# Scatter stage of a GNN kernel: VectorE's long two-input instructions cut into pieces or replaced by compares with column scalars

## The edit

The turned one-hot is no longer made of two comparisons of the source id but of one: prep also writes each edge's node group (source id divided by 25) to DRAM, it is loaded as `tile_hi`, and VectorE compares it with a column scalar, in 3 pieces of 9 tiles. `same` becomes 27 compares with a column scalar, one for each tile. The scan is cut into pieces of 8 features. The gate's argument is one multiply-add for each tile, 27 of 128 x 64, with the gate laid out by tile instead of by feature. `rows` is made in 9 pieces of 3 tiles. One load of 27 x 128 halves on 125 partitions is added per chunk, and two small VectorE instructions and one store to prep.

```diff
--- before.py
+++ after.py
@@ -41,6 +41,7 @@
 TROWS = -(-(N + 1 + P) // P) * P
 RW = 2 * D + 1
 GR = 3
+PIECE = 9
 NG = TC // GR
 PICKED = 10
 HALVED = PICKED // 2
@@ -382,6 +383,7 @@
     scan_rows = nc.dram_tensor("scan_rows", [EP, 2 * D], F32).ap()
     h_rows = nc.dram_tensor("h_rows", [N + 1, D], F32).ap()
     by_tile = nc.dram_tensor("by_tile", [T, P], F16).ap()
+    hi_by_tile = nc.dram_tensor("hi_by_tile", [T, P], F16).ap()
 
     with top:
         sb, _ = tiles(top, "all")
@@ -447,6 +449,8 @@
             zero = sb("zero", [P, TROWS * RW // P])
             src_turned = sb("src_turned", [P, T], I32)
             src_half = sb("src_half", [P, T], F16)
+            src_tenth = sb("src_tenth", [P, T])
+            hi_half = sb("hi_half", [P, T], F16)
             head = sb("head", [P, D + 1])
             ps_deg = ps("ps_deg", [P, 512])
             ps_misc = ps("ps_misc", [P, 2, 512])
@@ -487,10 +491,12 @@
                     sp.dma_start(xc_rows[N:N + 1, :], zero[0:1, 0:D + 1]).then_inc(xc_stored, 16)
                     sp.wait_ge(xc_ready, 2)
                     sp.dma_start(nodes(xc_rows[0:N, :]), xc[:].rearrange("b a d -> b (a d)")).then_inc(xc_stored, 16)
-                    sp.wait_ge(half_ready, 1)
+                    sp.wait_ge(half_ready, 2)
                     sp.dma_start(by_tile.rearrange("t p -> (t p)").rearrange("(q k) -> q k", k=T),
                                  src_half[:]).then_inc(half_put, 16)
-                    sp.wait_ge(half_put, 16)
+                    sp.dma_start(hi_by_tile.rearrange("t p -> (t p)").rearrange("(q k) -> q k", k=T),
+                                 hi_half[:]).then_inc(half_put, 16)
+                    sp.wait_ge(half_put, 32)
                     sp.wait_ge(head_got, 16)
                     sp.wait_ge(placed, 16 * NA)
                     sp.dma_start(first_rows[0:EP, :].rearrange("(p t) d -> p (t d)", t=T)[:, 0:D + 1],
@@ -543,6 +549,8 @@
                     link(v.tensor_tensor(curv_part[:, 2, :], curv_rest[:], curv_part[:, 1, :], ALU.subtract))
                     dve.wait_ge(turned_loaded, 16)
                     v.tensor_scalar(src_half[:], src_turned[:], float(CENTRE), None, ALU.subtract).then_inc(half_ready, 1)
+                    link(v.tensor_scalar(src_tenth[:], src_turned[:], 1.0 / NA, 0.5 / NA - 0.5, ALU.mult, ALU.add))
+                    v.tensor_scalar(hi_half[:], src_tenth[:], ROUND, ROUND, ALU.add, ALU.subtract).then_inc(half_ready, 1)
 
                     dve.wait_ge(loaded, 32)
                     for i, full, hi, lo in ((0, src_f, None, src_lo[:]), (1, dst_f, dst_hi[:], dst_lo[:])):
@@ -661,15 +669,15 @@
             w_curv = sb("w_curv", [P, D])
             b_curv = sb("b_curv", [P, D])
             diff = sb("diff", [P, TC])
-            gate = sb("gate", [P, D, TC])
+            gate = sb("gate", [P, TC, D])
             rows = sb("rows", [P, 2, TC, RW])
             sums = sb("sums", [P, 2, TC, RW])
             tile_src = sb("tile_src", [P, TC, P], F16)
             same = sb("same", [P, 2, TC, P])
+            tile_hi = sb("tile_hi", [NB, TC, P], F16)
             before = sb("before", [P, TC, P], BF16)
             turned_hot = sb("turned_hot", [NB, TC, P], BF16)
             hot_lo = sb("hot_lo", [P, TC, NA], BF16)
-            next_id = sb("next_id", [NB, 1])
             picked = sb("picked", [P, TC, NA])
             curv_src = sb("curv_src", [P, 2, TC])
             dup = sb("dup", [P, 2, TC])
@@ -707,6 +715,8 @@
                         for k in range(2):
                             c = g * 2 + k
                             sp.wait_ge(same_made, c + 1)
+                            sp.dma_start(tile_hi[:], bc(hi_by_tile[bass.ds(c * TC, TC), :].unsqueeze(0), [NB, TC, P])
+                                         ).then_inc(tile_loaded, 16)
                             sp.dma_start(tile_src[:], bc(by_tile[bass.ds(c * TC, TC), :].unsqueeze(0), [P, TC, P])
                                          ).then_inc(tile_loaded, 16)
                             sp.wait_ge(fill_turned, c + 1)
@@ -757,26 +767,26 @@
                     dve.sem_inc(fill_scanned, 1)
                     dve.sem_inc(sent[0], 1)
                     link(v.tensor_scalar(spare[:], lane[:], float(N + 1), None, ALU.add))
-                    link(v.tensor_scalar(next_id[:], node_id[:, 0:1], float(NA), None, ALU.add))
                     link(v.memset(rows[:, :, :, 2 * D:RW], 1.0))
                     link(v.memset(fill_out[:], 0.0))
 
                     def find(c, link):
 
-                        dve.wait_ge(tile_loaded, c * 16 + 16)
-                        link(v.tensor_scalar(before[0:NB, :, :], tile_src[0:NB, :, :], next_id[:, 0:1], None, ALU.is_ge))
-                        v.scalar_tensor_tensor(out=turned_hot[:], in0=tile_src[0:NB, :, :], scalar=node_id[:, 0:1],
-                                               in1=before[0:NB, :, :], op0=ALU.is_ge, op1=ALU.subtract
-                                               ).then_inc(hot_ready, 1)
+                        dve.wait_ge(tile_loaded, c * 32 + 32)
+                        for t0, n in pieces(TC, PIECE):
+                            ins = v.tensor_scalar(turned_hot[:, t0:t0 + n, :], tile_hi[:, t0:t0 + n, :], lane[0:NB, :],
+                                                  None, ALU.is_equal)
+                        ins.then_inc(hot_ready, 1)
                         link(v.tensor_tensor(hot_lo[:], bc(count_h[:, 0:NA].unsqueeze(1), [P, TC, NA]),
                                              bc(src_lo[:, bass.ds(c * TC, TC)].unsqueeze(2), [P, TC, NA]), ALU.is_equal))
 
                     def compare(c, k):
 
                         dve.wait_ge(same_free, c + 1)
-                        v.tensor_tensor(same[:, k, :, :], tile_src[:],
-                                        bc(src_c[:, bass.ds(c * TC, TC)].unsqueeze(2), [P, TC, P]),
-                                        ALU.is_equal).then_inc(same_made, 1)
+                        for i in range(TC):
+                            ins = v.tensor_scalar(same[:, k, i, :], tile_src[:, i, :], src_c[:, bass.ds(c * TC + i, 1)],
+                                                  None, ALU.is_equal)
+                        ins.then_inc(same_made, 1)
 
                     def count(c, k, link):
 
@@ -809,25 +819,29 @@
                         dve.wait_ge(fill_masked, c + 1)
                         dve.wait_ge(fill_turned, c + 3)
                         link(v.tensor_copy(in3[:, :, 0:1], out3[:, :, TC:W1]))
-                        v.tensor_tensor_scan(fill_out[:], fill_keep[:], fill_in[:], 0.0, ALU.mult,
-                                             ALU.add).then_inc(fill_scanned, 1)
+                        for f0, n in pieces(CF, 8):
+                            at = slice(f0 * W1, (f0 + n) * W1)
+                            ins = v.tensor_tensor_scan(fill_out[:, at], fill_keep[:, at], fill_in[:, at], 0.0, ALU.mult,
+                                                       ALU.add)
+                        ins.then_inc(fill_scanned, 1)
                         dve.wait_ge(fill_scanned, c + 2)
                         dve.wait_ge(index_ready, c + 1)
                         link(v.tensor_tensor(diff[:], curv_src[:, k, :], out3[:, D, 1:W1], ALU.subtract))
                         link(v.scalar_tensor_tensor(out=diff[:], in0=diff[:], scalar=-1.0, in1=diff[:], op0=ALU.mult,
                                                     op1=ALU.max))
-                        v.tensor_tensor(gate[:], bc(diff[:].unsqueeze(1), [P, D, TC]),
-                                        bc(w_curv[:].unsqueeze(2), [P, D, TC]), ALU.mult).then_inc(rows_made, 1)
-                        dve.wait_ge(rows_made, c * 2 + 1)
-                        v.tensor_tensor(gate[:], gate[:], bc(b_curv[:].unsqueeze(2), [P, D, TC]),
-                                        ALU.add).then_inc(arg_ready, 1)
+                        for i in range(TC):
+                            ins = v.scalar_tensor_tensor(out=gate[:, i, :], in0=w_curv[:], scalar=diff[:, i:i + 1],
+                                                         in1=b_curv[:], op0=ALU.mult, op1=ALU.add)
+                        ins.then_inc(arg_ready, 1)
 
                     def gated(c, k):
                         dve.wait_ge(gate_ready, c + 1)
                         dve.wait_ge(same_free, c + 1)
-                        v.tensor_tensor(rows[:, k, :, 0:D].rearrange("p t f -> p f t"), gate[:], out3[:, 0:D, 1:W1],
-                                        ALU.mult).then_inc(rows_made, 1)
-                        dve.wait_ge(rows_made, c * 2 + 2)
+                        for t0, n in pieces(TC, GR):
+                            ins = v.tensor_tensor(rows[:, k, t0:t0 + n, 0:D], gate[:, t0:t0 + n, :],
+                                                  out3[:, 0:D, 1 + t0:1 + t0 + n].rearrange("p f t -> p t f"), ALU.mult)
+                        ins.then_inc(rows_made, 1)
+                        dve.wait_ge(rows_made, c + 1)
 
```

(4 more changed lines are left out.)

## The computation

```python
# layer 0: row = src, col = dst (edges are sorted by dst)
cdiff = jnp.abs(curvature[row] - curvature[col])[:, None]
gate = jax.nn.sigmoid(cdiff * W_curv[:, 0] + b_curv)
msg = x[col] * gate
summed = jax.ops.segment_sum(msg, row, num_segments=N)
cnt = jax.ops.segment_sum(jnp.ones((msg.shape[0], 1), msg.dtype), row, num_segments=N)
# layer 1
sums = jax.ops.segment_sum(edge_attr, src, num_segments=n_nodes)
```

## Baseline

| what | value |
|---|---|
| time, median of 3 runs | 7308.1 us |
| the profiled execution: its own time, span | 7301.09 us, 7299.2 us |
| VectorE, L768 turned one-hot, two inputs, 125x3456 | 3817 ns, 30 times |
| VectorE, L777 `same`, two inputs, 128x3456 | 3758 ns, 30 times |
| VectorE, L812 scan, two inputs, 128x1820 | 3949 ns, 30 times |
| VectorE, L819 and L822, gate argument, two inputs, 128x1728 | 1957 ns each, 30 times each |
| VectorE, L828 `rows`, two inputs, 128x1728 | 3246 ns, 30 times |
| VectorE idle before L804 (the row indices), ended by GpSimd | 861.1 us of the stage |
| window 300 to 2060 us: busy VectorE, GpSimd | 831.50 us, 1521.60 us |

### Its profile

The page is one execution under the profiler, slowest core; times in us unless marked ns, Lnnn a source line. Parts: engine busy times, 40 slices in busy tenths (PEclk is TensorE's granted clock), DMA queues, the critical chain, the costliest instruction groups (busy, mean ns, idle before and its releaser), DMA issues. The chain is left out here.

```text
span 7299.2 us, 150569 instructions
## 1 busy us (share of the span) xinstructions
PE 4793.8 (66%) x58704; PEld 4070.9 (56%) x58704; DVE 5171.2 (71%) x8224; ACT 2626.3 (36%) x1616; POOL 5097.2 (70%) x4185
## 2 busy tenths in 40 slices
PE   4211111111104999889987999699979998599885
PEld 4211111111104777667776777577757776488884
DVE  7544444444414999789996999699979997666663
ACT  0111111111101555445553555355544554133331
POOL 3588888888840777667775777577757776177773
PEclk9655555555555999889997999799979998687875
DMA  6344444445431333323332333233323333033330
GB/s 254 75 73 73 73 73 73 73 73 73 59 71 40 108 117 117 104 84 118 118 112 73 119 117 117 65 118 120 120 85 101 119 119 106 21 78 78 78 77 26
DMA packets 435493, 674.91 MB, mean 92 GB/s; under 512 B 214817, under 2 KB 320189, under 8 KB 413619
## 3 DMA queue, kind: packets, MB, share of 16 engines
q0 software_dynamic: 232128, 183.26, 16.7%
q10 hardware_dynamic: 25920, 291.97, 10.0%
q1 hardware_dynamic: 177348, 198.40, 9.4%
HBM read 276.99 MB, written 396.14 MB: 92 GB/s over the span
## 5 line engine op out<-in xcount | busy, mean ns | idle before, releaser
L230 POOL DMA_INDIRECT sage_edges_got<-h_rows,all_index x2550 | 2632.7, 1032 | 1159.7 <-issue 1152.3
L280 PE MATMUL sage_edges_ps_feat<-sage_edges_hots,all_parts 125*64 125x320 bf16 x45000 | 3123.4, 300 | 141.9 <-DVE sage_edges_hots L252 141.3
L280 PEld LDWEIGHTS sage_edges_ps_feat<-sage_edges_hots,all_parts 125*64 125x64 bf16 x45000 | 2531.7, 110 | 710.8 <-DVE sage_edges_hots L252 193.0
L252 DVE TENSOR_SCALAR sage_edges_hots<-all_picked_src,all_node_id 125x1280 bf16<-125x1280 f16 x3750 | 1886.6, 566 | 132.2 <-PE sage_edges_ps_feat L280 71.0
L909 POOL DMA_INDIRECT table<-scatter_sums,scatter_to_row x810 | 1564.3, 1931 | 302.0 <-issue 179.6
L864 PE MATMUL scatter_ps_pick<-all_curv_part,scatter_turned_hot 125*128 125x25 bf16 x2430 | 70.1, 182 | 1275.3 <-DVE scatter_turned_hot L768 1275.3
L230 POOL DMA_INDIRECT last_edges_got<-h_rows,all_index x630 | 608.7, 966 | 327.4 <-issue 327.4
L864 PEld LDWEIGHTS scatter_ps_pick<-all_curv_part,scatter_turned_hot 125*128 125x128 bf16 x2430 | 67.2, 104 | 1280.9 <-DVE scatter_turned_hot L768 1280.9
L1121 ACT ACTIVATE sage_edges_both<-sage_run_max 128x1728 f32<-128x1728 f32 x150 | 498.2, 3321 | 681.8 <-DVE sage_run_max L1153 664.5
L1124 ACT ACTIVATE sage_edges_both<-sage_run_sum 128x1728 f32<-128x1728 f32 x150 | 496.1, 3307 | 495.0 <-DVE sage_run_sum L1153 495.0
L804 DVE TENSOR_TENSOR scatter_to_row<-all_src_f,scatter_diff 128x27 int32<-128x27 f32 x30 | 5.6, 187 | 861.3 <-POOLq L913 861.1
(11 more groups left out here) (313 smaller groups left out, 4885.7 us busy)
## 6 DMA issues: line engine op xcount, KB each, us to landing
scan_rows<-sage_edges_both ACTq DMA_DIRECT2D x150, 1728.0 KB
all_picked_src<-by_tile SPq DMA_DIRECT2D x180, 320.0 KB
sage_edges_got<-h_rows,all_index POOLq DMA_INDIRECT x2550
first_rows<-prep_zero SPq DMA_DIRECT2D x30, 877.5 KB
scatter_filled<-first_rows SPq DMA_DIRECT2D x30, 877.5 KB
scatter_tile_src<-by_tile SPq DMA_DIRECT2D x30, 864.0 KB, 4.5
scatter_rows<-in_edge SPq DMA_DIRECT2D x30, 864.0 KB, 6.4
sum_rows<-last_edges_both ACTq DMA_DIRECT2D x30, 864.0 KB
```

Of the source, the lines that this page charges most:

```text
L230: pool.indirect_dma_start(got[:, k, i, :], None, rows, bass.IndirectOffsetOnAxis(ap=index[:, k, i:i + 1], axis=0)).then_inc(self.gathered[ ...
L252: nc.vector.tensor_scalar(hots[:, (k * NA + a) % RING, :], tile_src[0:NB, k, PICKED - self.xt:PICKED, :].rearrange("b t e -> b (t e)"), no ...
L280: ins = nc.tensor.matmul(ps_feat[side * D:(side + 1) * D, q, 0:SPAN], parts[:, a, s, :], hots[:, (k * NA + a) % RING, at:at + SPAN], start ...
```

## A guess before measuring

The prediction took GpSimd's 810 indirect DMAs to bound the scatter stage. Saving 8.7 to 9 us in each of 30 chunks, some 268 us, off 7308 us, less VectorE's stretching, gave 7040 us, range 7012 to 7085 us.

## On the chip

The edit saved 2.5% of the run time.

The changed kernel takes 7124.5 us (median of 4 runs, 7115.9 to 7127.8) against 7305.6 us for the kernel before: a ratio of 0.9753, 95% interval 0.9736 to 0.977. It is faster, by 181 us where 268 were forecast, and its time lies above the forecast range.

The account below looks back on a forecast made before the run.

Parts of the forecast that it names:

- GpSimd bounds the scatter stage, and VectorE stretches its work: Scatter stage: 810 indirect DMAs on GpSimd set its time; VectorE's instructions stretch them by 300 us, about 10 us per chunk.
- a compare with a column scalar, which has one input from memory, does not hold GpSimd: Turned one-hot and `same`: an indirect DMA that meets a one-input compare of 1.11 us takes 1.68 us, against 1.56 undisturbed.
- GpSimd gets in between pieces wherever they are short: Scan, gate and `rows`: an indirect DMA waits only for the current piece's end, 1.3 us per chunk instead of 10.
- the price of the added load and of prep: Prep and the chunks' loads: the added load and the longer prep cost 1 to 3 us.
- nothing behind the stage changes: After the scatter stage: the remaining part of the kernel keeps its time.
- the sum itself: Scatter stage: saving 8.7 to 9 us in each of 30 chunks gives some 268 us, for a time of 7040 us.
- The strongest case against: VectorE's trains: back-to-back pieces never let GpSimd in, some 16 us per chunk instead of 10, about 7480 us.

## Afterwards

### Why the prediction was right in its direction and wrong in its size

**Right: GpSimd bounds the scatter stage, and VectorE stretches its work.** Beyond the 1.56 us that each takes undisturbed, the stage's 810 indirect DMAs lost 300.7 us before and 107.7 us after, 193.0 us less, and the stage became 193.3 us shorter, nearly the same number. The main cause of the gain is the two compares that now have one input, 159.1 us; the scan in pieces brings 62.9 us, while `rows` loses 24.3 us more and the two-input compare for `hot_lo` 6.0 us. VectorE's extra instructions cost nothing at the end: it idled 861.1 us for GpSimd before and 643.4 us after.

**Right for the small compares, not for the large ones: that a compare with a column scalar, which has one input from memory, does not hold GpSimd.** During the 27 compares for `same`, 128x128 each, 84 transfers wanted in and together lost 0.3 us, where the single two-input compare had cost 78.2 us. The turned one-hot's three compares of 125x1152 held all five transfers that wanted in while one of them ran, 3.2 us in all instead of 84.4 us: here the forecast came out well because in the other chunks no transfer came just then. With the compares alone changed the kernel took 7154.6 us against 7295.8. The forecast had leaned on a transfer of 1.68 us that overlaps a one-input compare of 1.11 us. But that transfer, started at 1099.94 us, wanted in at about 1100.06, before the compare began at 1100.11, and what it waited for was the end, at 1100.19, of the two-input instruction in front:

```profile
1098.23 1.96 DVE L822 TENSOR_TENSOR scatter_gate<-scatter_gate,scatter_b_curv 128x1728 f32<-128x1728 f32 x1
```

The Trainium skill, "SBUF — State Buffer", section "Who interferes with whom", says that a VectorE instruction with two SBUF inputs contends with a GpSimd instruction that reads SBUF and that one with a single SBUF input does not outside the two-port modes. These transfers read their row indices from SBUF, and the trace agrees with the first part. It agrees with the second for a one-input reduction of 0.86 us, during which 28 transfers of the changed kernel wanted in and none lost more than 0.02 us. Which mode the one-hot's compares ran in no run shows; they made 2.7 elements per ns and partition (1152 every 0.43 us), the two-input compare 0.92 (3456 in 3.76 us).

**Wrong, and the main cause of the miss: that GpSimd gets in between pieces wherever they are short.** The forecast charged 1.3 us of waiting per chunk, 39 us in all; 107.7 were left, and 81.1 of them fall in two trains, the nine pieces of `rows` (58.3 us) and the 27 of the gate (22.8 us). In most chunks the transfer that met the `rows` train 1.6 us in was held 2.23 us, over five ends of pieces, to the end of the train. The same pieces with a wait of VectorE after each lost 11.6 us, and the kernel took 7075.8 us; with waits in the gate as well, some 3 us were lost there instead of 24.2, and the kernel took 7055.7 us. With `rows` in one instruction instead of nine the transfers lost 52.4 us there: cutting it back to back had gained nothing and cost 5.9 us. The kernel before lost only 34.0 us there, because its transfers came later into the instruction, 1.9 us instead of 1.6. Where a transfer lands is a thing that the forecast left out. The scan's pieces, one every 0.52 us, behaved as forecast, 12.7 us instead of 75.6. The step leaned on one sight of a transfer among the 0.29 us pieces of the duplicate count, which took 1.63 us; each of those pieces is followed by a second instruction that reads out its accumulator, and the trains of `rows` and the gate have nothing of the kind. Whether that makes the difference was not tried.

**Too small: the price of the added load and of prep, put at 1 to 3 us.** The first transfer started 10.4 us later. VectorE begins 1.2 us later after prep, and it waited 13.2 us for the first chunk's loads instead of 2.7. In later chunks the loads run a chunk ahead and nothing waits.

**Nearly right: nothing behind the stage changes.** No code there does, but it took 5.2 us more in the profiled executions.

**Wrong by a little: the sum itself.** The forecast's terms give 300 us of stretching (10 us in each of 30 chunks) less 39 less 2 us, a saving of 259 us, and not the 268 that it took off 7308. The misses are 68.7 us of holding (107.7 less 39), 8.4 us at the start (10.4 less 2) and 5.2 us behind the stage, 82 us. Taken from 259 they leave 177 us, which is what lies between the two profiled spans (177.7). By medians the changed kernel came out 84.5 us above the forecast of 7040.

**The strongest case against** that the forecast named was that pieces issued back to back never let GpSimd in, at 7480 us. The trains of `rows` and the gate did hold it, but the price per chunk was 1.94 us and 0.76 us, since only the transfer that comes late into a train pays. The scan's train and the 27 compares for `same`, which also count as trains, did not.

### What to carry to other kernels

Where GpSimd writes DMA descriptors beside VectorE, first turn two-input instructions into one-input ones, such as a compare with a column scalar. That took 159 of 163 us off here, but one input alone is no guarantee: 27 small compares held nothing, three large ones held every transfer that met them. Cutting a two-input instruction without pauses helped for the scan and not for `rows` and the gate; with a pause of VectorE after each piece it helped for both. When VectorE has idle time, a semaphore wait after each piece is cheap (1.0 us per chunk here) and gave back 47 us. Count what each train costs in the timeline: nine pieces of `rows` cost 5.9 us more than the whole instruction, and work that is taken out of one place moves transfers into another.

### What the runs showed of the hardware that was not expected

- GpSimd could be passed over at the ends of VectorE instructions. In 30 trains of nine two-input pieces, one every 0.42 us, 28 of the 29 requests that came 1.6 us or later into the train were held to its end, while the five that came 0.5 to 1.1 us in lost 0.24 us at most. Against that, requests in the scan's train, with pieces every 0.52 us, got in at the next piece each time. In the gate's train requests 0.69 and 2.56 us in were not held at all, and those 4.43 us in were held 0.94 us in most chunks. The Trainium skill's "SBUF — State Buffer", section "Who interferes with whom", has the engine that issues first keep the shared ports for the whole instruction; these trains show a hold over several instructions. What decides which request is passed over stays open.
- A one-input instruction can hold GpSimd, and be slowed in turn. In the changed kernel and the three others that cut the scan and the gate, 13 transfers wanted in 0.05 us or more into one of the one-hot's compares of 125x1152, and all 13 were held, by 0.25 us or more. With the compares alone changed, the second of these compares took 0.85 us instead of 0.51 in 26 of 30 chunks, while a transfer that had been let in before it was under way.
- A transfer that had just been let in was not disturbed by the next long instruction: in the kernel before one ran its 1.44 us beside the 3.25 us one for `rows`, which had already begun.
- The part behind the stage, with the same code in all kernels, took between 5169.3 us (compares alone) and 5200.3 us (waits in `rows` and gate). Differences of 20 to 30 us between two such kernels can't be put down to the scatter stage without its own length from the trace.
